# Turning attention probabilities by DMA in a decoder layer, with a new order of ScalarE's weight pieces

### Which function is being tuned?

```python
x  = layernorm(x + attn(x))          # 16 heads of 16, softmax over 128 tokens
x  = layernorm(x + scan(x, ctx))     # decaying sums over the tokens, exp of x
x  = layernorm(x + experts(x))       # 8 experts, 256 -> 1024 -> 256, gelu

# attn: q, k, v = x@wq+bq, x@wk+bk, x@wv+bv
scores = softmax(einsum('bhse,bhte->bhst', q, k) * scale, axis=-1)
att    = einsum('bhst,bhte->bhse', scores, v)
return concat_heads(att) @ wo.T + bo

# experts: top_k with K = 128 of 128 tokens, so every expert takes every token
out = gate[..., None] * (gelu(x @ W1 + b1) @ W2 + b2), summed over experts
```

### What was edited?

For pairs 2 to 7 the probabilities are no longer turned on TensorE. ScalarE writes their high float16 part (p_hi) from SBUF, VectorE their low part (p_lo), and two DMA transposes per unit, issued by SyncE, put the turned parts where TensorE's value products read them. The tables of steps are changed to that: in STEADY the first two units' value products move from items -45 and -43 to -36 and -35. ScalarE now does its weight pieces of an item ahead of the exponentials of that item. In the first stage two weight pieces are split earlier on ScalarE and two later, the first up product of all does its x2t_hi terms before it waits for x2t_lo, and in pair 1's routing two steps come earlier (items 45 and 47 in place of 50 and 51).

```diff
--- before.py
+++ after.py
@@ -176,6 +176,8 @@
         probs = sb("probs", [P, 2, 2, HQ, S])
         pt_hi = sb("pt_hi", [P, 2, 2, HQ, S], F16)
         pt_lo = sb("pt_lo", [P, 2, 2, HQ, S], F16)
+        p_hi = sb("p_hi", [P, 2, 2, HQ, S], F16)
+        p_lo = sb("p_lo", [P, 2, 2, HQ, S], F16)
         inv_sum = sb("inv_sum", [P, UNITS, HC])
         att = sb("att", [P, PAIR, D])
         att_hi = sb("att_hi", [P, C, PAIR * S], F32R)
...
@@ -375,6 +380,14 @@
         def second(p):
             return p == 1
 
+        def by_dma(p):
+
+            return p >= 2
+
+        def turns(p):
+
+            return UNITS * (p - 2)
+
         def head_banks(p):
 
             if second(p):
@@ -473,6 +486,17 @@
                 sp.wait_ge((up_done, down_done)[i], last_reader(n - 1, q) + 1)
                 for part, t in enumerate(((w1_hi, w1_lo), (w2_hi, w2_lo))[i]):
                     sp.dma_start(piece(t, i, q).bitcast(F32), by_piece(w_parts[n % E, i, part, q], i)).then_inc(kept_loaded[i][q], 16)
+
+            def turn_probs(p, u):
+
+                if u >= 2:
+                    sp.wait_ge(pv_ps, QUADS * p + 2 * (u - 1))
+                sp.wait_ge(p_hi_ready, turns(p) + u + 1)
+                sp.dma_start_transpose(pt_hi[:, u % 2].rearrange("p i h t -> p (i h) t"),
+                                       p_hi[:, u % 2].rearrange("p i h t -> p (i h t)")).then_inc(pt_loaded[u % 2], 16)
+                sp.wait_ge(p_lo_ready, turns(p) + u + 1)
+                sp.dma_start_transpose(pt_lo[:, u % 2].rearrange("p i h t -> p (i h) t"),
+                                       p_lo[:, u % 2].rearrange("p i h t -> p (i h t)")).then_inc(pt_loaded[u % 2], 16)
 
             def store(p):
                 sp.wait_ge(out_ready, p + 1)
@@ -507,6 +531,9 @@
 
             for n in range(VISITS):
                 for k in range(len(ITEMS[n])):
+                    for p, s in steps(FIRST_ITEM[n] + k):
+                        if s in TURN and by_dma(p):
+                            turn_probs(p, TURN.index(s))
                     for visit, i, q in splits(n, k):
                         load_piece(sequence(visit, i, q) + RAW)
                     for visit, i, q in splits(n, k):
@@ -563,8 +590,11 @@
                 if j == 0:
                     pe.wait_ge(kd_ready, C * p + c + 1)
                     pe.wait_ge(q_ready, chunk_done(p, c))
+                if u == 2 and second(p):
+                    pe.wait_ge(att_ready, UNITS * p + 2)
+                if u == 2 and by_dma(p):
+                    pe.wait_ge(shifted, QUADS * (p - DIRECT) + 4)
                 if u == 2 and not first(p):
-                    pe.wait_ge(att_ready, UNITS * p + 2)
                     if second(p - 1):
                         pe.wait_ge(x2_biased, p)
                 if first(p) and u == 1:
@@ -608,8 +638,15 @@
                     pe.wait_ge(v_step, 5 * (p + 1))
                 if first(p) and u >= 2:
                     pe.wait_ge(probs_ready, QUADS)
+                if by_dma(p):
+                    if u == 0:
+                        pe.wait_ge(shifted, QUADS * (p - DIRECT + 1))
+                    if u >= 2:
+                        pe.wait_ge(att_ready, UNITS * p + (u - 1))
+                    pe.wait_ge(pt_loaded[u % 2], 32 * ((turns(p) + u) // 2 + 1))
                 for i in range(2):
-                    pe.wait_ge(pt_ready, QUADS * p + (2 * u + i + 1))
+                    if not by_dma(p):
+                        pe.wait_ge(pt_ready, QUADS * p + (2 * u + i + 1))
                     for h in range(HQ):
                         slot = i * HQ + h
                         ps = value_bank(p, u)[:, slot * 3 * VW:(slot + 1) * 3 * VW]
@@ -655,7 +692,7 @@
                 for u in range(UNITS):
                     if s == SCORES[u]:
                         scores(p, u)
-                    if s == TURN[u]:
+                    if s == TURN[u] and not by_dma(p):
                         turn_probs(p, u)
                     if s == VALUES[u]:
                         weigh_values(p, u)
@@ -705,6 +742,8 @@
                                                   start=False, stop=kc == C - 1, skip_group_check=True)
                     mm.then_inc(logits_ps, 1)
                 if part == 4:
+                    if second(b):
+                        pe.wait_ge(shifted, QUADS * (b + 1 - DIRECT) + 4)
                     pe.wait_ge(gate_all_ready, b + 1)
                     for t in range(PAIR):
                         mm = nc.tensor.transpose(gate_banks(b)[0][0:3 * E, t * S:(t + 1) * S],
@@ -735,10 +774,11 @@
                 unit = FIRST_UNIT[n] + u
                 if u == 0:
                     for p in active(n):
-                        if JOIN[p] == n:
+                        if JOIN[p] == n and n > 0:
                             pe.wait_ge(x2t_ready, C * (p + 1))
                     if n == 0:
                         pe.wait_ge(v_step, 5 + 1)
+                        pe.wait_ge(x2t_hi_ready, C)
                 weights(n, 0, u * G // units(n))
                 if unit >= 2:
                     pe.wait_ge(gelu_done, unit - 1)
@@ -750,7 +790,15 @@
                 else:
                     for k in range(2):
                         cols = slice((2 * u + k) * P, (2 * u + k + 1) * P)
-                        for kc in range(C):
+                        if unit == 0:
+                            ps = up_ps[0][:, k * TOK:(k + 1) * TOK]
+                            for kc in range(C):
+                                nc.tensor.matmul(ps, w1h[:, kc, cols], tokens(x2t_hi, kc, n), start=kc == 0, stop=False)
+                                nc.tensor.matmul(ps, w1l[:, kc, cols], tokens(x2t_hi, kc, n), start=False, stop=False)
+                            pe.wait_ge(x2t_ready, C)
+                            for kc in range(C):
+                                mm = nc.tensor.matmul(ps, w1h[:, kc, cols], tokens(x2t_lo, kc, n), start=False, stop=kc == C - 1)
+                        for kc in range(0 if unit == 0 else C):
                             mm = product(up_ps[unit % 2][:, k * TOK:(k + 1) * TOK], w1h[:, kc, cols], w1l[:, kc, cols],
                                          tokens(x2t_hi, kc, n), tokens(x2t_lo, kc, n), kc == 0, kc == C - 1)
                 mm.then_inc(up_done, 1)
@@ -862,7 +910,13 @@
                         for i in range(2):
                             act.wait_ge(shifted, QUADS * (p - DIRECT) + (2 * u + i + 1))
                             nc.scalar.activation(probs[:, u % 2, i], probs[:, u % 2, i], ACT.Exp).then_inc(probs_ready, 1)
-                    if s == TURN[u]:
+                    if s == TURN[u] and by_dma(p):
+                        for i in range(2):
+                            act.wait_ge(probs_ready, QUADS * p + (2 * u + i + 1))
+                        if turns(p) + u > 1:
+                            act.wait_ge(pt_loaded[u % 2], 32 * ((turns(p) + u) // 2))
+                        nc.scalar.activation(p_hi[:, u % 2], probs[:, u % 2], ACT.Copy).then_inc(p_hi_ready, 1)
+                    if s == TURN[u] and not by_dma(p):
                         for i in range(2):
                             g = 2 * u + i
                             act.wait_ge(pt_ps, QUADS * p + (g + 1))
@@ -970,14 +1024,24 @@
                         hidden_hi(*unit)
                     if kind == "U":
                         hidden(visit, u)
+                    for p, s in steps(FIRST_ITEM[n] + k):
+                        if s not in BY_TABLE:
+                            attend(p, s)
+                        if s in ROUTE and s not in BY_TABLE:
+                            route(p, ROUTE.index(s))
                     for part in FIRST_ROUTE.get(FIRST_ITEM[n] + k, []):
-                        route(0, part)
-                    for p, s in steps(FIRST_ITEM[n] + k):
-                        attend(p, s)
-                        if s in ROUTE:
-                            route(p, ROUTE.index(s))
+                        if ROUTE[part] not in BY_TABLE:
+                            route(0, part)
                     for visit, i, q in splits(n, k):
                         split_hi(visit, i, q)
+                    for part in FIRST_ROUTE.get(FIRST_ITEM[n] + k, []):
+                        if ROUTE[part] in BY_TABLE:
+                            route(0, part)
+                    for p, s in steps(FIRST_ITEM[n] + k):
+                        if s in BY_TABLE:
+                            attend(p, s)
+                        if s in ROUTE and s in BY_TABLE:
+                            route(p, ROUTE.index(s))
 
 
         @block.vector
@@ -1061,13 +1125,18 @@
                         for i in range(0 if direct(p) else 2):
                             g = 2 * u + i
                             dve.wait_ge(max_ready, QUADS * p + (g + 1))
-                            if u >= 2:
+                            if u >= 2 and not by_dma(p):
                                 dve.wait_ge(pt_ps, QUADS * p + (g - 3))
```

(23 more changed lines are left out.)

### What did one profiled run look like?

How to read it: one execution, slowest core, us unless ns; L and a number is a source line. 1 busy time by engine, 2 the same in 40 slices (tenths; PEclk the granted TensorE clock), 3 DMA queues, 4 the chain that set the end, 5 groups by cost and what they waited for, 6 DMA issues and landing times.

```text
span 932.8 us, 17982 instructions
## 1 busy us (share of the span) xinstructions
PE 898.2 (96%) x6739; PEld 819.7 (88%) x6739; DVE 590.0 (63%) x1221; ACT 577.7 (62%) x993; POOL 80.2 (9%) x116
## 2 busy tenths in 40 slices
PE   7898788999999999999999999999999999999997
PEld 6788788889888999899988989989998999899997
DVE  6878788777655576655566574655766554333574
ACT  7667777666566555666555665665556665444684
POOL 4220102001100012000120010200120000000000
PEclk8999999999999999999999999999999999999999
DMA  8639998767654554555554554545545545555340
GB/s 252 214 124 341 344 305 299 265 231 249 215 175 144 178 171 137 181 159 169 170 159 149 169 170 146 180 143 184 163 133 171 162 156 181 192 181 170 113 136 12
DMA packets 144694, 172.45 MB, mean 185 GB/s; under 512 B 11208, under 2 KB 110816, under 8 KB 144608
## 3 DMA queue, kind: packets, MB, share of 16 engines
q1 hardware_dynamic: 144608, 171.29, 57.4%
HBM read 135.60 MB, written 35.65 MB: 184 GB/s over the span
## 4 chain that ended last, share of the span: by engine, by line
PE 83%; DVE 6%; ACT 4%; issue 1%; POOL 1%; POOLq 0%; ACTq 0%; DVEq 0%
PE down_ps L775 12%; PE up_ps L535 12%; PE down_ps L776 12%; PE down_ps L777 12%; PE up_ps L537 12%; PE up_ps L536 12%; PE bank L602 2%; PE bank L579 1%; PE bank L557 1%; PE bank L535 1%; PE bank L537 1%; PE bank L536 1%; DVE w_lo L987 1%; ACT h_all L917 1%; DVE acc L1183 1%
## 5 line engine op out<-in xcount | busy, mean ns | idle before, releaser
L917 ACT ACTIVATE h_all<-up_ps,b_all 128x512 f32<-128x512 f32 (+1 forms) x296 | 182.4, 631 | 269.2 <-PE up_ps L537 260.4
L987 DVE TENSOR_TENSOR h_lo<-h_all,h_hi 128x512 fp32r<-128x512 f32 x256 | 177.0, 691 | 224.2 <-ACT h_hi L908 223.5
L775 PE MATMUL down_ps<-w_hi,h_hi 128*128 128x256 f32 x1024 | 295.7, 289 | 3.2 <-DVE acc L1183 2.9
L777 PE MATMUL down_ps<-w_hi,h_lo 128*128 128x256 f32 x1024 | 290.4, 284 | 0.0
L776 PE MATMUL down_ps<-w_lo,h_hi 128*128 128x256 f32 x1024 | 290.4, 284 | 0.0
L535 PE MATMUL up_ps<-x2t_hi,w_hi 128*128 128x512 f32 (+1 forms) x592 | 222.3, 376 | 2.6 <-DVE x2t_lo L987 1.5
L537 PE MATMUL up_ps<-x2t_hi,w_lo 128*128 128x512 f32 (+1 forms) x592 | 216.8, 366 | 0.0
L536 PE MATMUL up_ps<-x2t_lo,w_hi 128*128 128x512 f32 (+1 forms) x592 | 216.0, 365 | 0.0
L775 PEld LDWEIGHTS down_ps<-w_hi,h_hi 128*128 128x128 f32 x1024 | 195.5, 191 | 12.0 <-issue 2.5
L776 PEld LDWEIGHTS down_ps<-w_lo,h_hi 128*128 128x128 f32 x1024 | 196.4, 192 | 6.8
L777 PEld LDWEIGHTS down_ps<-w_hi,h_lo 128*128 128x128 f32 x1024 | 196.3, 192 | 0.0
(11 more groups left out here) (205 smaller groups left out, 992.1 us busy)
## 6 DMA issues: line engine op xcount, KB each, us to landing
w_hi<-w_parts SPq DMA_DIRECT2D x200, 256.0 KB, 3.0
w_lo<-w_parts SPq DMA_DIRECT2D x200, 256.0 KB, 3.2
w_raw<-in_w_dram SPq DMA_DIRECT2D x96, 256.0 KB, 4.0
w_parts<-w_hi SPq DMA_DIRECT2D x64, 256.0 KB, 3.9
w_parts<-w_lo SPq DMA_DIRECT2D x64, 256.0 KB, 4.1
x_in<-in_x_dram SPq DMA_DIRECT2D x8, 256.0 KB, 3.9
ctx_sb<-in_ctx_dram SPq DMA_DIRECT2D x8, 256.0 KB, 3.9
out_dram<-acc SPq DMA_DIRECT2D x8, 256.0 KB, 2.6
```

The lines of the kernel that those rows point to most:

```text
L775: nc.tensor.matmul(ps, hi, w2h[:, c, :], start=c == 0 and j == 0, stop=False, skip_group_check=True)
L777: mm = nc.tensor.matmul(ps, lo, w2h[:, c, :], start=False, stop=c == FC - 1 and j == PAIR - 1, skip_group_check=True)
L917: a = nc.scalar.activation(h_all[:, unit % HALL, k * wide:(k + 1) * wide], up_ps[unit % 2][:, k * wide:(k + 1) * wide], ACT.Gelu_apprx_tan ...
L987: return nc.vector.tensor_tensor(dst, src, hi.bitcast(F32), ALU.subtract)
```

### What were the times without the change?

| | |
|---|---|
| median of 3 runs | 932.95 us (932.55 to 936.01) |
| the profiled execution | 934.52 us, span 932.8 us |
| TensorE (PE) busy | 898.2 us, 96% |
| VectorE (DVE) busy | 590.0 us, 63% |
| ScalarE (ACT) busy | 577.7 us, 62% |
| DMA queue q1 | 57.4% of 16 engines' span |
| mean granted TensorE clock | 0.988 |

### What did the forecast say?

TensorE was taken to set the time: 933 us, less 19 for the transposes, plus 1.5 for new waits, less 2 for the reordering, gives 913.5 us; predicted 913 us, range 904 to 923.

### Faster or slower?

New time over old: 0.9831, so faster.

The changed kernel took 918.67 us (917.94 to 919.49, four runs) against 934.48 us (932.55 to 936.4, four runs) of the kernel before: a ratio of 0.9831, with a 95% interval of 0.9819 to 0.9844. That is 15.8 us less; 913 us had been forecast, in a range from 904 to 923.

What follows compares the result with a forecast made beforehand.

Steps and rivals of the forecast that it cites:

- What bounds the kernel: Steady part: TensorE sets the time, busy for all of a 100 us stretch at full clock; VectorE and ScalarE about 60%.
- The price of a block: Eight transposes on TensorE: about 0.8 us, from starts 0.79 and 0.80 us before the next product's, against 1.04 modelled.
- 24 blocks at that price, 19 us: Turning for six pairs, four units each, leaves TensorE: 24 x 0.8 gives about 19 us less.
- The same splits from SBUF, about even: ScalarE and VectorE do the same splits from SBUF instead of PSUM, about even, and are not the limit.
- New waits for the transposed parts, 1 to 2 us: Third unit, six items (about 9 us) before its value product, waits a little if transposes are slow; 1 to 2 us in all.
- No wait of TensorE for a weight piece: Weight loads queued behind the DMA transposes have over ten items of slack.
- The order of work at the start, 2 us: First 200 us, where TensorE idles some 4.7 us of 25 in one stretch: reordering gives back 1 to 3 us.
- The other side, transposes of 8 us each: Third and fourth units' value products hold TensorE 3 us or more, weight loads queue: about 950 us; slower had chance 0.04.

### Why was the prediction right in its direction and 5 us too low?

The main cause of the outcome: TensorE set the time, and 192 of its 128x128 float32 transposes, in 24 blocks of eight, were taken from it. With the transposes moved to the DMA and no change of order the kernel took 921.5 us against 934.9. With the same transposes done twice on TensorE it took 954.9 us. The 20 blocks of pairs 3 to 7 carry what the transposes brought: doubled they cost 17.5 us, and taken away they gave 14.1 us.

- **What bounds the kernel: right for pairs 3 to 7.** TensorE was busy for 100.00 us of the 100 from 400 us on, at a granted clock of 1.00, and is for 99.83 of 100 us after. Before, no wait of TensorE is listed from 255 to 795 us.
- **The price of a block: a little too low.** It had been taken as 0.8 us from the starts of the instructions around it. Doubled in pairs 3 to 7, a block cost 17.5 / 20 = 0.87 us. The start of the next product leaves out that its second matmul comes 0.08 us later too. The modelled length of 1.04 us is too long.
- **24 blocks at that price, 19 us: wrong, and this is the step that failed.** Only the 20 blocks of pairs 3 to 7 lay in the stretch where TensorE never waits. They gave 14.1 us; 17.5 us less 2.5 us of new waits would be 15.0, and the other 0.9 us, about 0.2 us a pair, stay open. Pair 2's four blocks lay between 156 and 191 us and gave nothing: that pair's stretch, up to about 254 us, went from 96.6 to 97.0 us. With pair 2 put back on TensorE the kernel took 917.7 us, no more than the 918.7 us of the full change. The price of a block in the steady part had been carried into a stretch in which TensorE waits for others.
- **Why pair 2's share went:** two of its four blocks stood right ahead of a wait for VectorE's adding of an expert's output, and filled time that TensorE had to wait in any case. With such a block on TensorE the wait ending at 157.2 us was 1.14 us, without it 2.00 us, and the adding started at the same time; with the blocks doubled the waits fell from 1.21 and 1.30 us to 0.34 and 0.43. The gain of the other two was eaten up: TensorE waits 0.6 us for ScalarE at 183.0 us, which it did not before, and has a mean granted clock of 0.72 over the 6 us from 156.2 on (1.00 with pair 2 on TensorE). An estimate from these numbers: the lower clock costs 0.28 x 6 = 1.7 us, and the waits grew by 0.8, 0.6 and 0.7 us, together 3.8 us against 4 x 0.87 = 3.5 us that the blocks had taken; measured is a loss of 0.5 us. The adding for which TensorE waits until 186.7 us now stands behind the low part of pair 2's fourth unit: with that unit one item later the wait there fell from 2.0 to 0.5 us, but 1.3 us came up at the unit's own value product 9 us later, and the time stayed at 917.8 us. How much of this stretch is the full DMA queue and how much ScalarE's load was not separated.
- **The same splits from SBUF, about even: right in size.** A unit's high and low part take 1.05 and 1.23 us, before twice 0.60 and twice 0.68 us, and ScalarE and VectorE are busy for 576.5 and 586.0 us in place of 577.7 and 590.0.
- **New waits for the transposed parts, 1 to 2 us: right in kind, a little small.** The unit named, the third, is the one that waits: 2.5 us in all over five pairs. One item more between turning and value product took the time to 916.5 us. A transpose lands in 3.5 to 3.6 us, near the 3.0 to 3.2 us of a plain transfer from which it had been judged. No wait of TensorE for a weight piece came up after 150 us, as forecast.
- **The order of work at the start, 2 us: right, somewhat more.** The changes of order alone took the kernel to 931.5 us from 934.9, 3.4 us (2.2 to 4.5), all before 160 us and 2.6 us of it before 101 us. The kernel with the transposes done twice, unchanged before 150 us, was 0.7 us early at that place too, so the size is not known to better than that.
- **The other side, transposes of 8 us each: did not come.** The Trainium skill, in "Advanced Engine Details and Errata", section "X-Bar Transpose (TRN2)", says that transposing DMAs are as fast as regular ones on this chip. By the time to landing the trace nearly agrees (3.5 and 3.6 us against 3.3 and 3.5 us for plain weight transfers in the same kernel); by the time that they keep the DMA engines busy it does not (some 1.5 us against 0.82 us).

Put right, the sum for the profiled execution reads: 934.5 us, less 17.5 for 20 blocks, plus 2.5 for waits, plus 0.5 for pair 2, less 2.8 at the start, is 917.2 us; it took 918.1. That the forecast of 913.5 us came as near as this owes something to luck: a price 0.07 us a block too low hid 1.7 us of what pair 2 did not give.

### What carries over to other kernels?

Price an instruction on the full engine by what two of them cost more than one, or by the starts around it, and not by its modelled length; and count it only in the stretches where that engine never waits. A pair's 32 transposes were worth 3.5 us in the steady part and nothing in a pair where half of them filled a wait. Moving work off TensorE to the DMA adds a longer chain (high part, low part, two transfers, 5.8 to 6.9 us here from the start of p_hi to the release of the value product that had waited), so look at each consumer's distance in the table; one item more was worth 2.2 us. A wait that is removed can come back at the next step of its chain.

### What did the runs show of the hardware?

- **A DMA transpose occupies the DMA engines nearly twice as long as a plain copy of its size.** The queue's share rose from 57.4% of 932.8 us to 66.6% of 916.4 us, so 535.4 to 610.3 us of sixteen engines' time. If the plain transfers took what they did before, that is 74.9 us for 48 transposes, 1.56 us each. With the eight of pair 2 back on TensorE the share is 65.4% of 916.0 us, 11.2 us less, 1.4 us each. Before, 171.29 MB took 535.4 us, which is 0.82 us for 0.262 MB (an average over all transfers). In a stretch with transposes of two units the DMA is full at a low rate, and in a later one at a higher rate it is not (kernel after, windows):

```profile
504.00:512.00 8.00, 6.81 (x58) 5.93 (x57) 7.69 (x15) 5.06 (x8) 0.00 (x0) 1.00 0.95 138
520.00:528.00 8.00, 8.00 (x58) 7.46 (x58) 3.68 (x8) 3.12 (x6) 0.11 (x1) 1.00 0.79 243
```

- **SyncE takes longer to issue one.** Two of them and two plain transfers behind, in the timeline of the kernel after:

```profile
182.88 1.32 SPq L495 DMA_TRANSPOSE pt_hi<-p_hi  x1
...
184.25 1.36 SPq L498 DMA_TRANSPOSE pt_lo<-p_lo  x1
...
185.65 0.75 SPq L476 DMA_DIRECT2D w_raw<-in_w_dram  x1
...
186.45 0.56 SPq L482 DMA_DIRECT2D w_parts<-w_hi  x1
```

  VectorE had made that low part by 183.05 us, and its transpose was issued at 184.25 us, right after the issue of the high part's had ended, so the first delayed the second. The 24 of each kind took 1.2 to 2.5 us to issue, by the median 1.28 and 1.34 us; plain transfers of 256 KB took 0.47 to 0.65 us by the median, single ones up to 2.4 us.
- **TensorE's transposes are cheap in a full stream.** The Trainium skill, in "VectorE: DVE Perf Modes", section "The three transpose paths", gives 390 ns for a 128x128 tile on TensorE and 1,309 ns by DMA, for 2-byte data. Here a float32 tile in a block of eight costs TensorE 0.87 / 8 = 0.11 us of its stream, while its single length in the trace is 0.27 us. A DMA transpose of eight 2-byte tiles lands in 3.5 us, well under an estimate of 8 x 1,309 ns = 10.5 us from that section's figure.
- **The clock fell behind one longer wait and not behind another.** In the kernel after, TensorE stood still for 2.0 us up to 157.2 us, and over the four us from there it had a mean granted clock of 0.58, three of them at 0.50, the lower level of 1.2 GHz; then it was at full again. The other kernels with that wait of 2.0 to 2.1 us (the DMA transposes without the changes of order, pair 2's fourth unit one item later, the third value product one item later) show the same 0.72 over six us. With 1.1 to 1.2 us of waiting there (the kernel before, the changes of order alone, pair 2 on TensorE) the clock was 1.00. But the second wait of 2.0 us, which ended at 186.7 us, was followed by a clock of 1.00. So the length of the wait alone does not decide it, and what does was not tried.
